# Row-wise softmax with DMA transposes in the cross-attention, and another division of labour in the preparation of a decoder layer

### What is the reference?

```
x = layernorm(x + time_mix(x))        # RWKV style: R, K, V projections to 1024, exp, cumsum, Wo
x = layernorm(x + cross(x, ctx))      # one head of width 256
x = layernorm(x + ffn(x))             # 8-bit rows, ternary w1 and w2, depthwise conv, silu

cross: q = LN(x) @ Wq + bq; k = LN(ctx) @ Wk + bk; v = LN(ctx) @ Wv + bv
       softmax(q k^T / 16, axis=keys) @ v @ Wo + bo
ffn:   h = quant(x) @ tern(w1)^T; h = silu(conv3(h)); quant(h) @ tern(w2)^T
```

### Which lines change?

Attention: it now runs in 16 steps, one for each tile of 128 queries. The scores have queries as rows, 1601 keys in banks 0 to 3. VectorE takes the row's maximum from these scores themselves, and it goes as a bias into the exponential. The peak products and the shift rows are gone. The exponentials (128 x 1664, a high and a low half, float16) are turned to keys by queries by two DMA transposes on SyncE's queue in each step, and the product with `vals` follows two steps behind. The normalised tokens `zh` and the quantised rows `xqh` are turned by DMA as well, not on TensorE. The border product ("edge", one column for each channel tile) stands after the last step.

Preparation: the context and the folded weights are loaded before the projection weights. The context tiles are transposed in float32 and split on the way out of PSUM (high half ScalarE, low half VectorE). The projection weights are scaled on ScalarE and split on ScalarE and GpSimd instead of VectorE; the first key product waits only for the key weights. The product of `WVT` and `WOX` comes earlier, that of `WQT` and `WKT` is read out last.

```diff
-            for i, n in enumerate(("WrT", "WkT", "WvT")):
-                load(w32[:, i], a[n].rearrange("(k p) n -> p k n", p=P), "d_wrkv")
...
+            load(ctx32[:, 0:KT - 1, 0:D2], a["ctx"][0:(KT - 1) * P].rearrange("(k p) n -> p k n", p=P), "d_ctx")
+            load(ctx32[0:KTAIL, KT - 1, 0:D2], a["ctx"][(KT - 1) * P:TK], "d_ctx")
+            for i, n in ((1, "WkT"), (2, "WvT"), (0, "WrT")):
+                load(w32[i], a[n].rearrange("(k p) n -> p k n", p=P), ("d_w0", "d_wk", "d_w2")[i])
...
+            def turn(dst, src, done):
+                eng.dma_start_transpose(dst, src).then_inc(S[done], 16)
+
+            def turn_z(j):
+                eng.wait_ge(S["z_lo"], j + 1)
+                if j:
+                    used(eng, "filled", ("qk", j - 1, 1))
+                turn(zT.rearrange("p h k (t n) -> p (h k t) n", n=P), zh.rearrange("p h k t n -> p (h k t n)"), "d_z")
+
+            def turn_p(n):
+                b = n % 2
+                for h, (ready, done) in enumerate((("p_hi", f"d_hi{b}"), ("p_lo", f"d_lo{b}"))):
+                    eng.wait_ge(S[ready], n + 1)
+                    if n >= 2 and h == 0:
+                        eng.wait_ge(S["pv_ps"], n - 1)
+                    turn(pT[b][:, h], p16[:, b, h], done)
+
+            def turn_xq(j):
+                eng.wait_ge(S["xq_lo"], j + 1)
+                turn(xqT[:, j].rearrange("p h k (t n) -> p (h k t) n", n=P), xqh.rearrange("p h k t n -> p (h k t n)"), "d_xq")
...
+            turn_z(0)
...
+            turn_z(1)
+            eng.wait_ge(S["p_zero"], 1)
+            for n in range(NT):
+                turn_p(n)
+                j, t = divmod(n, TPC)
+                if t == TPC - 1:
+                    if j:
+                        turn_xq(j - 1)
+                    if j + 2 < NCH:
+                        turn_z(j + 2)
...
+            for m, i in enumerate((1, 2, 0)):
+                if m:
+                    eng.wait_ge(S["w_scaled"], m + 1)
+                    eng.tensor_copy(wrkv[0][:, i], w32[i]).then_inc(S["w_hi"], 1)
+                eng.wait_ge(S["w_hi"], m + 1)
+                eng.tensor_tensor(wrkv[1][:, i], w32[i], wrkv[0][:, i], ALU.subtract).then_inc(S["w_ready"], 1)
...
-            for n in range(NX):
-                j, k = divmod(n, KT)
-                s = n % 3
+            eng.wait_ge(S["g_out"], NU)
+            eng.memset(p16[:, :, :, TK:KT * P], 0.0).then_inc(S["p_zero"], 1)
+            for n in range(NT):
+                j, t = divmod(n, TPC)
+                b = n % 2
                 eng.wait_ge(S["p_hi"], n + 1)
-                if n >= 3:
-                    eng.wait_ge(S["pv_ps"], n - 2)
-                eng.tensor_tensor(p16[1][:, s], p32[:, s], p16[0][:, s], ALU.subtract).then_inc(S["p_lo"], 1)
-                if j == 2 and k in (3, 5, 8, 10):
-                    ternary((3, 5, 8, 10).index(k))
...
+            def weight_scaled(i):
+                eng.wait_ge(S[("d_w0", "d_wk", "d_w2")[i]], 16)
+                return eng.activation(w32[i], w32[i], ACT.Copy, scale=WS)
...
+            for g in range(KG):
+                cs = slice(4 * g * P, min(4 * (g + 1), KT) * P)
+                first, second = (ps[:, bank, 0:cs.stop - cs.start] for bank in KEY_BANKS[g % 2])
+                eng.wait_ge(S["kt_ps"], 2 * g + 1)
+                eng.activation(keysT[:, 0, cs], first, ACT.Copy).then_inc(S["kt_hi"], 1)
+                eng.wait_ge(S["kt_ps"], 2 * g + 2)
+                eng.activation(keysT[:, 2, cs], second, ACT.Copy).then_inc(S["kt_hi"], 1)
+                eng.activation(keysT[0:DB, 3, cs], second[0:DB], ACT.Copy).then_inc(S["kt_hi"], 1)
+                if g == 0:
+                    weight_scaled(0).then_inc(S["w_scaled"], 1)
             for k in range(KT):
-                eng.wait_ge(S["v_sum"], k + 1)
-                eng.activation(vals[:, 0, k, 0:C], vrow[:, k % 2], ACT.Copy).then_inc(S["v_hi"], 1)
...
+                    for kc, (k0, w) in enumerate(KEY_CHUNKS):
+                        eng.activation(p32[:, b, k0:k0 + w], ps[:, kc, 0:w], ACT.Exp, bias=ebias[:, n:n + 1], scale=1 / PS).then_inc(S["p_out"], 1)
+                    eng.wait_ge(S["p_out"], KCH * (n + 1))
+                    if n >= 2:
+                        eng.wait_ge(S[f"d_hi{b}"], 16 * (n // 2))
+                    else:
+                        eng.wait_ge(S["p_zero"], 1)
+                    eng.activation(p16[:, b, 0, 0:TK], p32[:, b], ACT.Copy).then_inc(S["p_hi"], 1)
...
-            def weight_low(i):
-
-                raw, parts = w32[:, i], [w[:, i] for w in wrkv]
-                eng.wait_ge(S["w_hi"], i + 1)
-                stt(parts[1], raw, WS, parts[0], ALU.mult, ALU.subtract).then_inc(S["w_ready"], 1)
-
-            for i in range(3):
-                weight_low(i)
...
+            for g in range(KG):
+                cs = slice(4 * g * P, min(4 * (g + 1), KT) * P)
+                first, second = (ps[:, bank, 0:cs.stop - cs.start] for bank in KEY_BANKS[g % 2])
+                eng.wait_ge(S["kt_hi"], 3 * g + 1)
+                eng.tensor_tensor(keysT[:, 1, cs], first, keysT[:, 0, cs], ALU.subtract).then_inc(S["kt_lo"], 1)
+                eng.wait_ge(S["kt_hi"], 3 * g + 3)
+                eng.tensor_tensor(keysT[up, 2, cs], second[up], keysT[up, 2, cs], ALU.subtract).then_inc(S["kt_lo"], 1)
+
+            for k in range(KT):
+                eng.wait_ge(S["v_hi"], k + 1)
+                stt(vals[:, 1, k, 0:C], ps[:, V_BANKS[k % 5], 0:C], 1 / WS, vals[:, 0, k, 0:C], ALU.mult, ALU.subtract).then_inc(S["v_lo"], 1)
...
-                    elif kind == "peak":
-                        t, (kc,) = i, kc
-                        eng.wait_ge(S[f"bank{bank}_filled"], n + 1)
-                        eng.tensor_reduce(peak[:, t, kc:kc + 1], ps[:, bank, 0:KEY_CHUNKS[kc][1]], AX_X, ALU.max).then_inc(S[f"bank{bank}_read"], 1)
...
+            def largest(n, kc):
+
+                eng.wait_ge(S["s_ps"], KCH * n + kc + 1)
+                return eng.tensor_reduce(peak[:, n % 2, kc:kc + 1], ps[:, kc, 0:KEY_CHUNKS[kc][1]], AX_X, ALU.max)
+
+            def exponent_bias(n):
+
+                j, t = divmod(n, TPC)
+                b, const = n % 2, cm[:, 2 + j % 2, t:t + 1]
+                then(eng.tensor_reduce(top[:, 0, b:b + 1], peak[:, b], AX_X, ALU.max))
+                then(stt(top[:, 1, b:b + 1], top[:, 0, b:b + 1], const, const, ALU.add, ALU.subtract))
+                ts(ebias[:, n:n + 1], top[:, 1, b:b + 1], -1 / PS, ALU.mult, math.log(WS), ALU.add).then_inc(S["bias_ready"], 1)
...
+            def pv_out(n):
+
+                bank, tile, total = 6 + n % 2, xres[:, n], rsum[:, n % 2:n % 2 + 1]
+                eng.wait_ge(S["pv_ps"], n + 1)
+                then(eng.reciprocal(total, ps[:, bank, C:C + 1]))
+                stt(tile, ps[:, bank, 0:C], total, tile, ALU.mult, ALU.add).then_inc(S["pv_read"], 1)
...
+            for g in range(KG):
+                tiles = range(4 * g, min(4 * (g + 1), KT))
+                eng.wait_ge(S["ctx_normed"], tiles[-1] + 1)
+                eng.wait_ge(S["ctx_twice"], g + 1)
+                if g >= 2:
+                    eng.wait_ge(S["kt_hi"], 3 * (g - 1))
+                    eng.wait_ge(S["kt_lo"], 2 * (g - 1))
+                for bank in KEY_BANKS[g % 2]:
+                    for n, k in enumerate(tiles):
+                        cols = ctx32[:, k, 0:P] if bank in (6, 0) else ctx32[:, k, P:2 * P]
+                        last = eng.transpose(ps[:, bank, n * P:(n + 1) * P], cols, ident32[:, :])
+                    last.then_inc(S["kt_ps"], 1)
...
-                    elif kind == "peak":
-
-                        t, (kc,) = i, kc
-                        k0, w = KEY_CHUNKS[kc]
-                        eng.wait_ge(S["q_hi"], 2 * j + 2)
-                        q = slice(t * P, (t + 1) * P)
-                        mm(ps[:, bank, 0:w], qT[:, b, 0, q], keysT[:, 0, k0:k0 + w], True, False)
-                        last = mm(ps[:, bank, 0:w], qT[:, b, 2, q], keysT[:, 2, k0:k0 + w], False, True)
...
+            def scores(n, kc):
+
+                j, t = divmod(n, TPC)
+                b, q, (k0, w) = j % 2, slice(t * P, (t + 1) * P), KEY_CHUNKS[kc]
+                if t == 0 and kc == 0:
                     eng.wait_ge(S["q_lo"], 2 * j + 2)
-                    used(eng, "read", ("shift", j, 0))
-                if n >= 2:
-                    eng.wait_ge(S["p_out"], n - 1)
-                for m, (kb, qb) in enumerate(((0, 0), (1, 0), (0, 1), (2, 2), (3, 3))):
-                    last = mm(ps[0:w, SCORE_BANK + n % 2], keysT[:, kb, k * P:k * P + w], qT[:, b, qb], m == 0, m == 4)
+                if n:
+                    eng.wait_ge(S["p_out"], KCH * (n - 1) + kc + 1)
+                elif kc == 0:
+                    eng.wait_ge(S["bank0_read"], 1)
+                for m, (kb, qb, h) in enumerate(((0, 0, P), (1, 0, P), (0, 1, P), (2, 2, P), (3, 3, DB))):
```

(132 more changed lines are left out.)

427 lines of the change are left out of this document (152 added, 275 removed).

### Where does the old version spend its time?

How to read it: one execution, slowest core, us unless ns; L and a number is a source line. 1 busy time by engine, 2 the same in 40 slices (tenths; PEclk the granted TensorE clock), 3 DMA queues, 4 the chain that set the end, 5 groups by cost and what they waited for, 6 DMA issues and landing times.

```text
span 616.2 us, 7589 instructions
## 1 busy us (share of the span) xinstructions
PE 462.9 (75%) x2595; PEld 280.0 (45%) x2595; DVE 470.9 (76%) x931; ACT 332.6 (54%) x481; POOL 286.5 (46%) x271
## 2 busy tenths in 40 slices
PE   0265798899899999989689979978787881813680
PEld 0243444455454554555355645645454451303570
DVE  5666478898999899996886573796469747898694
ACT  2523456567456546563353754563354636895664
POOL 4312378877858867670233432477532330003730
PEclk9997899999999999998799999999799995885595
DMA  8805000000000000022000000000000000000003
GB/s 286 270 1 171 0 2 1 2 0 1 0 5 31 1 1 1 1 65 72 1 2 0 1 2 1 2 0 2 1 0 1 2 2 0 0 0 0 2 14 123
DMA packets 13290, 16.39 MB, mean 27 GB/s; under 512 B 1728, under 2 KB 11073, under 8 KB 13252
## 3 DMA queue, kind: packets, MB, share of 16 engines
q1 hardware_dynamic: 13252, 15.90, 7.9%
HBM read 13.81 MB, written 2.10 MB: 26 GB/s over the span
## 4 chain that ended last, share of the span: by engine, by line
DVE 38%; PE 33%; ACT 11%; POOL 9%; issue 8%; DMA 1%; ACTq 0%; DVEq 0%; POOLq 0%
PE ps L1190 31%; DVE reg L705 11%; DVE reg L892 3%; DVE stats L711 3%; POOL reg L444 2%; POOL reg L404 2%; DVE xres L705 2%; DVE xres L702 2%; DVE reg L701 2%; POOL reg L338 2%; DVE reg L702 2%; ACT reg L472 2%; ACT xres L685 1%; ACT reg L563 1%; ACT reg L570 1%
## 5 line engine op out<-in xcount | busy, mean ns | idle before, releaser
L1190 PE MATMUL ps<-reg 128*128 128x512 f16 (+2 forms) x892 | 204.4, 388 | 26.0 <-ACT reg L570 8.8
L1190 PEld LDWEIGHTS ps<-reg 128*128 128x128 f16 (+2 forms) x892 | 114.2, 131 | 114.0 <-ACT reg L570 13.9
L430 POOL TENSOR_TENSOR reg<-reg 128x512 f16<-128x512 f32 x52 | 62.4, 1199 | 136.2 <-ACT reg L597 134.9
L1190 PE MATMUL ps<-vals,reg 128*128 128x257 f16 (+1 forms) x624 | 79.3, 277 | 0.1
L1190 PE MATMUL ps<-reg,keysT 128*128 128x512 f16 (+1 forms) x260 | 68.1, 396 | 0.8 <-ACT reg L522 0.8
L1190 PEld LDWEIGHTS ps<-vals,reg 128*128 128x128 f16 (+1 forms) x624 | 60.2, 99 | 18.0 <-issue 1.1
L593 ACT ACTIVATE reg<-ps,reg 128x512 f32<-128x512 f32 x52 | 35.6, 685 | 60.6 <-PE ps L1190 60.3
L892 DVE TENSOR_REDUCE reg<-ps 128x1 f32<-128x512 f32 x64 | 33.9, 568 | 27.6 <-PE ps L1190 27.4
L705 DVE SCALAR_TENSOR_TENSOR reg<-ps,reg 128x512 f32<-128x512 f32 x64 | 43.1, 674 | 15.1 <-issue 7.5
L705 DVE SCALAR_TENSOR_TENSOR reg<-ps,cols,reg 128x512 f32<-128x512 f32 x64 | 47.5, 741 | 6.8 <-PE ps L1190 4.4
L705 DVE SCALAR_TENSOR_TENSOR reg<-ps,ffc,reg 128x511 f32<-128x511 f32 (+2 forms) x56 | 45.6, 823 | 8.4 <-ACT reg L528 5.5
(11 more groups left out here) (177 smaller groups left out, 755.9 us busy)
## 6 DMA issues: line engine op xcount, KB each, us to landing
xres<-in_x SPq DMA_DIRECT2D x4, 512.0 KB, 5.6
out<-xres SPq DMA_DIRECT2D x4, 512.0 KB, 2.9
reg<-in_xw SPq DMA_DIRECT2D x1, 1280.0 KB, 7.8
xres<-in_ctx SPq DMA_DIRECT2D x1, 1152.0 KB
reg<-in_xT SPq DMA_DIRECT2D x2, 514.0 KB, 7.9
reg<-in_xT SPq DMA_DIRECT2D x2, 513.0 KB, 3.9
reg<-in_WrT SPq DMA_DIRECT2D x1, 1024.0 KB, 7.1
reg<-in_WkT SPq DMA_DIRECT2D x1, 1024.0 KB, 9.3
```

Of the source, the lines that this page charges most:

```text
L430: eng.tensor_tensor(p16[1][:, s], p32[:, s], p16[0][:, s], ALU.subtract).then_inc(S["p_lo"], 1)
L1190: return eng.matmul(out_, lhsT, rhs, start=start, stop=stop, skip_group_check=loose)
```

### What were the times without the change?

| what | value |
|---|---|
| time, median of 3 | 616.9 us |
| the profiled execution: time, span | 618.09 us, 616.2 us |
| mean granted TensorE clock | 0.917 |
| TensorE / VectorE / ScalarE / GpSimd busy | 462.9 / 470.9 / 332.6 / 286.5 us |
| 0 to 74 us (preparation): TensorE, VectorE busy | 31.1, 48.0 us |
| 74 to 285 us (time mixing): TensorE, VectorE busy | 194.6, 186.8 us |
| 285 to 310 us (attention begins): TensorE, VectorE busy | 19.2, 21.4 us |
| 310 to 500 us (attention): TensorE, VectorE, ScalarE, GpSimd busy | 165.3, 129.4, 100.3, 79.7 us |
| 128x128 float16 transposes on TensorE, 285 to 500 us | 48 of `zh` and 48 of `xqh`, 3.7 us each group |

### What happened to the run time?

Faster: a run takes 2.6% less time than it did.

The changed kernel takes 600.52 us (median of 4 runs, 597.6 to 603.41) against 616.75 us: a ratio of 0.9735, interval 0.9686 to 0.9784. The profiled execution is the fastest of its runs, 597.6 us with a span of 595.8 us; so the traces differ by 20.4 us and the medians by 16.2. The trace says where the time moved.

The account below looks back on a forecast made before the run. The prediction took the attention to be paced by TensorE, busy 165.25 of 190 us, with VectorE close to second bottleneck. It summed 616.9 - 15 (preparation) - 20 (attention) = 582 us, between 562 and 612.

Parts of the forecast that it names:

- 15 us from the preparation: Preparation: weight splits and weight products leave the path, 16 us; dearer float32 transposes and cheaper PSUM splitting about cancel; taken as 15 us.
- 20 us from the attention: Attention: 37 us saved on TensorE, against about 17 us for filling and draining the deeper pipeline, leaves 20 us.
- the weight splits go from VectorE to ScalarE and GpSimd: Preparation: VectorE's three weight splits, 6.92 us on the chain, move to ScalarE and GpSimd and leave the path.
- the weight products run before the context is ready: Preparation: 9.32 us of weight products that followed the normalised context run before it is ready and leave the path.
- the weighing of an older tile covers the maximum and the exponential: Attention: scores have a single set of banks, but weighing an older tile hides the wait for maximum and exponential.
- 10 to 11 us a tile: Attention: VectorE, with 33.9 us of maxima and 129.42 us in all, comes close to being the second bottleneck.
- 37 us of TensorE's work go: Attention: the peak products, 29.2 us, and some 8 us of transposes go from TensorE.
- filling and draining the deeper pipeline costs 17 us: Attention: the last tile's exponential, two halves, transposes and weighing cost about 17 us against the saving.
- The estimate of 5.6 us each: Attention: a 416 KB DMA transpose takes a 512 KB load's landing time, 5.6 us; the pair, 11 us, about fits a step.
- The feared way to 730 us: Attention: DMA transposes at 10 us each make a step 20 us, adding some 150 us; slower overall was given 0.15.
- the forecast's 9.2 us: Attention: scores and weighing for one tile of 128 queries take 9.2 us on TensorE, beside query and hidden products.

### Why was the prediction right in its direction, with a gain more than twice the measured one?

The kernel became 16.2 us faster, 616.75 to 600.52 us (20.4 us in the profiled executions). The forecast was 35 us, in two terms: 15 us from the preparation and 20 us from the attention. In the traces the terms are 8.5 and 12.3 us.

The main cause that the experiments show is one and the same in both: while GpSimd runs an instruction, many of VectorE's operations stand still, and they are on the path. With GpSimd's low half of the probabilities cut to 64 columns, the kernel took 581.0 us, 19.5 us less than the changed kernel; with a GpSimd instruction of 2.88 us (the one cut had 3.24 us) put back behind it, on spare memory that nothing reads, it took 597.4 us. Below, "lengthening" is what VectorE's operations took beyond the usual time of their form; every operation so lengthened lies beside a GpSimd instruction. Part of this cost was there before the change (16.1 us of lengthening in the attention, 30.8 us after), so the 19.5 us are not all shortfall.

- **Preparation: the weight splits go from VectorE to ScalarE and GpSimd, "and so leave the path".** This step failed. They left VectorE's queue, but not its time: one VectorE operation on 128 x 13 elements took 4.07 us, beside a GpSimd split of 4.06 us, and 0.17 us elsewhere; two more took 2.07 and 4.24 us beside the next two. Such lengthening grew from 4.6 to 14.5 us, so VectorE's busy time up to the first scan stayed at 49.4 us. With GpSimd's weight instructions cut into eighths, and nothing else changed, the latter two took 1.1 us together, the first scan came 5.2 us earlier and the kernel took 593.5 us. That is most of the 6.5 us by which this term was too large.
- **Preparation: the weight products run before the context is ready, and so leave the path.** This step failed in part. They do start at 24.1 us and not at 36.4 us, but 7.33 us of them are still on the chain (9.32 us before), and VectorE, whose order has their reading ahead of the normalisation of the context, stood idle 2.81 us for them. With the 3.9 us of the lengthened operation this used up what the earlier start had given: the context was normalised at 41.2 us before and at 41.3 us after. No run put the reading behind the normalisation.
- **Attention: "the weighing of an older tile covers the maximum and the exponential".** This is the overlap that failed. The scores of the next tile need the banks that the exponential reads, and the exponential needs VectorE's maximum and bias; so a delay of VectorE reaches TensorE. The scores waited 6 times for the exponential, 15.7 us in all, and with GpSimd's low half short only twice, 4.5 us. The forecast gave VectorE 10 to 11 us a tile, and it was busy 175.0 us, 10.9 us a tile; that this agrees is partly luck, since 30.8 of the 175.0 us are lengthening, nearly twice the 16.1 us in the rows that it went by. ScalarE's wait for the bias, 71.5 us, is mostly slack: it was still 59.6 us with the low half short.
- **Attention: 37 us of TensorE's work go (the products for the maxima, 29.2 us, and some 8 us of transposes).** This term was mis-sized, and it is the larger error of the two in this sum: TensorE's busy time in the attention fell by 15.2 us, 196.9 to 181.7. A first part lies in how the rows were read. In the trace the end of one group of matmuls overlaps the start of the next, so the busy times of the groups add up to more than the engine's. In the kernel before (the products for the maxima are the first and third lines):

```profile
330.23 0.59 PE L1190 MATMUL ps<-keysT,reg 128*128 128x512 f16 x2
330.66 1.24 PE L1190 MATMUL ps<-reg,keysT 128*128 128x512 f16 x5
331.74 0.66 PE L1190 MATMUL ps<-keysT,reg 128*128 128x512 f16 x4
332.23 1.49 PE L1190 MATMUL ps<-vals,reg 128*128 128x257 f16 x12
```

  The first group is busy 0.59 us and takes 0.43 us of the engine's time. If these products and the transposes of `zh` and `xqh` are left out of the trace of before, TensorE's busy time falls by 22.5 us, to 174.5, and not by 36.6 us. With GpSimd's low half short it was 175.0 us. The remaining 6.7 us up to 181.7 came with a lower granted clock, for nearly the same 1083 matmuls (see below).
- **Attention: filling and draining the deeper pipeline costs 17 us.** This was too high. TensorE's idle time in the whole stretch rose by 2.9 us, 32.1 to 35.0. Behind the last scores the stretch went on for 29.2 us (4.1 us before), but TensorE stood idle in only 8.9 us of them, 7.1 us of it waiting for VectorE (window, length, busy of PE, PEld, DVE, ACT and POOL, granted clock, DMA share, GB/s):

```profile
455.00:484.20 29.20, 20.31 (x142) 14.95 (x143) 20.33 (x49) 6.76 (x9) 5.44 (x2) 0.82 0.27 57
...
477.31 6.87 PE L1213 MATMUL ps<-vals,reg 128*128 128x257 f16 x39 [7.05 <-DVE xres L748]
```

  So the measured term is 15.2 less 2.9 us, where the forecast had 37 less 17: two errors that in part cancel. With GpSimd's low half short the attention had 21.9 us less busy time of TensorE than before the change and 10.8 us less idle time, 32.7 us in all; that run leaves out work that both kernels do, so it shows what the waits cost and not what the change alone could give.
- **The Trainium skill has the rule.** "SBUF — State Buffer", section "Who interferes with whom", states that a VectorE instruction with two SBUF inputs contends with a GpSimd instruction that reads SBUF, as do copies and `tensor_scalar` in a two-port mode, and that the loser stands fully still until the other's instruction ends. The traces agree: 4.07 us beside 4.06 us, and 2.85 us beside 2.86 us. The section says that `tensor_reduce` never contends, and the traces agree here too: of the maxima of 512 scores in the attention, which read PSUM, 10 lay wholly beside a GpSimd instruction, and none took over 0.69 us, as long as the others.
- **The transposes were no limit.** The estimate of 5.6 us each was pessimistic: the median from issue to landing is 3.4 us. TensorE waited 3.5 us for DMA in the attention, and with each of the 32 transposes of probabilities done twice the kernel took 602.4 us, the same within the noise. The feared way to 730 us had no ground here.
- **A cost that the sum lacked: the granted clock.** Its mean was 0.96 in the attention before and 0.90 after; with GpSimd's low half short TensorE's idle time was 21.3 us and not 35.0, and the clock 0.95. TensorE in the changed kernel:

```profile
332.08 4.28 PE L1213 MATMUL ps<-keysT,reg 128*128 128x512 f16 x20
336.30 4.50 PE L1213 MATMUL ps<-vals,reg 128*128 128x257 f16 x39
340.64 4.29 PE L1213 MATMUL ps<-keysT,reg 128*128 128x512 f16 x20
344.86 4.50 PE L1213 MATMUL ps<-vals,reg 128*128 128x257 f16 x39
351.74 6.86 PE L1213 MATMUL ps<-keysT,reg 128*128 128x512 f16 x20 [2.37 <-ACT reg L638]
358.52 4.90 PE L1213 MATMUL ps<-vals,reg 128*128 128x257 f16 x39
```

The 20 matmuls of scores took 4.29 us at a granted clock of 1.00 (2.4 GHz), in a run of tiles without gaps, and 6.86 us behind a gap, where the mean clock was 0.56, most of the time at the lower level of 1.2 GHz. Where nothing waits, a tile follows the one before it after 8.6 us (332.08 to 340.64); the forecast's 9.2 us for it was about right. The average over 16 tiles was 13.5 us (216.7 / 16), the query and hidden products, the fill and the drain included.

The time mixing, untouched, took 196.0 and 195.6 us, and the stretch behind the attention 110.8 and 111.6 us: nothing was gained or given back there. Two things stay open. One is how the remaining 9.5 us of lengthening in the preparation, with the splits in eighths, would pay if it were gone. The other is why the lengthening in the attention doubled although GpSimd was busy less there (89.9 us before, 79.2 us after): its low half now comes in one instruction of 3.24 us and not in pieces of 1.2 us with idle time between them, but cut into four pieces that run back to back it still lengthened VectorE by 25.5 us, and the kernel took 599.1 us.

### What carries over to other kernels?

Work moved from VectorE to GpSimd is not gone from VectorE: look in the trace for small VectorE operations whose duration equals the GpSimd instruction beside them, and count each unbroken stretch of GpSimd's work as a possible stop of VectorE where small VectorE operations are on the path. Cutting the GpSimd instruction helped where one or two small operations waited for a long one (5.2 us in the preparation), and not where a chain of four met four pieces back to back, since each waited for one piece (216.7 and 216.5 us in the attention).

Before the busy time of a group of matmuls is taken as what its removal saves, lay the group beside its neighbours in time: here groups of 36.6 us freed 22.5 us. And a product that is issued earlier does not leave the path if the reading of its result stands, in another engine's order, ahead of what is on the path (2.81 us here).

ScalarE is the other place to send such work: it took the weight scaling here, and no lengthening of VectorE was seen without a GpSimd instruction beside it.

### What did the runs show of the hardware that was not expected?

- A GpSimd instruction that shares no data with VectorE lengthened a VectorE operation on 128 x 4 elements from 0.16 to 2.85 us.
- DMA transposes landed 3.4 us after their issue in the median of 40, 32 of them of 128 x 1664 float16 elements (416 KB); at 72 transposes in place of 40 the median was 3.7 us. A plain load of 512 KB took 5.6 us in the same kernel.
- GpSimd's time stayed harmful at a finer grain: with four instructions of 1.01 us in each of the 16 attention steps, 39 VectorE operations were lengthened, by 25.5 us in all; with one of 3.24 us, 20 operations by 30.8 us.
